# Attention plus routed experts on one core: indirect transfers tied to TensorE's probability transpositions, normalised rows moved to the expert buffers' memory, weights loaded ahead of small vectors

### What is the reference?

```
# x: (1, 2048, 256), 16 query heads in 4 groups (one K/V head each), D = 128
xn = layernorm(x)
# attention on xn: q, gate, k, v = xn @ w_qkv.T
q = rope(layernorm(q)); k = rope(layernorm(k))
attn = softmax(causal(q @ k.T / sqrt(D)))
a = ((attn @ v) * sigmoid(gate)) @ w_o.T
# experts on xn: top 2 of 8
top_vals, top_idx = top_k(xn @ w_router, 2)
y = sum over the two experts e of softmax(top_vals)[e] * (relu(xn @ w_fc[e])**2 @ w_proj[e])
return x + a + y
```

### What does the change do?

Four things change.

1. Each of the 32 scatters waits, beside its data, until TensorE has done probability step 20 + 3n (n = 0 to 31); each of the 32 gathers until step 440 + 3n. The adds of the gathered rows get due times that go along with this.
2. `xn` gets memory under the expert buffers instead of under K and V. So the V tile 8 no longer waits for the scatters; the first load of expert weights does.
3. In the start, the identity (64 KB) has a load and a semaphore of its own, and the loads are issued in the order x part 0, identity, the two weight blocks (640 KB each), x part 1, layernorm vectors, angles, mask and router constants, x parts 2 and 3.
4. The scheduler takes the begin of each tile from a table of 129 numbers (`BEGIN`) instead of a formula, and new numbers in `DUE`; the evictions of the expert slots become due relative to when they are ready. So the order of the steps on every engine changes throughout the program, but not the steps themselves.

```diff
+SCATTER_AT, SCATTER_EVERY = 20, 3
+GATHER_AT, GATHER_EVERY = 440, 3
+MOE_EVICTS = ("xs_hi", "xs_lo", "square", "hid_hi", "hid_lo", "y_take")
-DUE = {"start": 25.18, "per_step": 1.16, "per_chunk": 0.51, "per_tile": 3.1, "scale": 1.0, "qkv": -45.57,
...
+BEGIN = [31.0, 35.87, 39.38, 44.76, 50.46, 60.0, 57.39, 64.88, 73.6, 79.05, 83.36, 92.74, 102.49, 111.92,
...
+DUE = {"qkv": -45.53, "rope": -9.65, "turn": -85.23, "v_lo": -233.02, "gate": 4.17, "inv": 9.78,
+       "turn_gate": 11.61, "og": 6.12, "out": 20.62, "out_add": -2.3, "scores": -12.06, "max": -6.43,
+       "exp": 23.64, "prob_step": 1.94, "pv": 7.88, "p_hi": -64.18, "p_lo": 0.95, "moe": 351.6,
+       "moe_step": 36.21, "moe_evict": -8.47, "route": 31.35, "scatter": 120.53, "next_w": -28.2, "wo": 125.84,
+       "comb": 192.56, "window": 0.02}
...
     for q in range(4):
         add("sp", ("x_load", q), 0.5, [], 0, 512)
         if q == 0:
-            add("sp", ("const_load",), 2.0, [], 0, 190)
+            add("sp", ("ident_load",), 0.5, [], 0, 64)
             add("sp", ("w_load", 0, 0), 0.5, [], 0, 640)
             add("sp", ("w_load", 0, 1), 0.5, [], 0, 640)
+        if q == 1:
+            add("sp", ("ln_load",), 2.0, [], 0, 260)
             add("sp", ("angle_load", 0, 0), 0.5, [], 0, 64)
-            add("sp", ("ln_load",), 2.0, [], 0, 260)
-            add("sp", ("angle_load", 0, 1), 0.5, [], 0, 64)
+            add("sp", ("const_load",), 1.5, [], 0, 130)
+    add("sp", ("angle_load", 0, 1), 0.5, [], 0, 64)
...
-            add("pool sc", ("scatter", t, j), 1.27, [("route_c",), ("fill", FILLS - 1)], DUE["scatter"] + DUE["scatter_step"] * (2 * t + j), 2.0)
+            add("pool sc", ("scatter", t, j), 1.27, [("route_c",), ("fill", FILLS - 1), ("turn_probs", *prob_steps[SCATTER_AT + SCATTER_EVERY * (2 * t + j)])],
+                DUE["scatter"], 2.0)
...
-            add("act QKV", ("kv_take", g, t), 0.48, [("KV", g, t), ("pv", g - 1, T - 1, 1, t // 2) if g else None,
-                                                     ("scatter", T - 1, 1) if n_t == T // 2 else None],
+            add("act QKV", ("kv_take", g, t), 0.48, [("KV", g, t), ("pv", g - 1, T - 1, 1, t // 2) if g else None],
...
-        add("sp moe", ("fc_load", m), 1.2, [("pj_lo", m - 1) if m else ("route_c",)], at - 12, 3.0)
+        add("sp moe", ("fc_load", m), 1.2, [("pj_lo", m - 1) if m else ("scatter", T - 1, 1)], at - 12, 256)
...
-            add("pool ga", ("gather", t, j), 1.27, [("y_store", NSLOT - 1), free if j == 0 else None], at, 2.0)
+            tile = prob_steps[GATHER_AT + GATHER_EVERY * (2 * t + j)]
+            add("pool ga", ("gather", t, j), 1.27, [("y_store", NSLOT - 1), ("turn_probs", *tile), free],
+                begin[tile[0], tile[1], tile[2]], 2.0)
+        add("dve comb", ("comb", t), 1.05, [("gather", t // 4 * 4 + 3, 1)], begin[tile[0], tile[1], tile[2]] + DUE["comb"])
...
-            key = (now if start <= now + DUE["window"] else start, due[step])
+            when = due[step]
+            if step[0] in MOE_EVICTS:
+                when = start + DUE["moe_evict"]
+            key = (now if start <= now + DUE["window"] else start, when)
...
-        with nc.sbuf_tensor("xn_rows", [P, 4, 2, S // 2], F32) as xn_rows:
-            pass
+        with nc.sbuf_tensor("xn", [P, T, C], F32) as xn:
+            pass
         expert_raw = sb("expert_raw", [P, CT, C])
...
                     w.wait_ge(xs_filled, 16 * FILLS)
-                    pool.indirect_dma_start(xs, bass.IndirectOffsetOnAxis(place[:, j, t:t + 1], 0), xn[t], None)\
+                    w.wait_ge(pt_filled, SCATTER_AT + SCATTER_EVERY * (2 * t + j) + 1)
+                    pool.indirect_dma_start(xs, bass.IndirectOffsetOnAxis(place[:, j, t:t + 1], 0), xn[:, t, :], None)\
...
                 elif kind == "gather":
                     t, j = a
                     w.wait_ge(y_stored, 16 * NSLOT)
+                    w.wait_ge(pt_filled, GATHER_AT + GATHER_EVERY * (2 * t + j) + 1)
...
-                    if (g, t) == (0, T // 2):
-                        w.wait_ge(scattered, 16 * 2 * T)
```

More of the change, by code:

```diff
@@ L91, in due_times @@
 def due_times():
-    begin, now = {}, DUE["start"]
+    begin = {}
     for g in range(G):
@@ L96, in due_times, with prob_order @@
             for p in range(HG // 2):
[L97 to L100, removed]
-    return begin
+                begin[g, t, p] = BEGIN[(g * T + t) * 2 + p]
+    for g in range(G):
+        begin[g, T, 0] = begin[g, T, 1] = begin[g + 1, 0, 0] if g + 1 < G else BEGIN[-1]
+    return begin
+def prob_order():
+    return [(g, t, p, i) for g in range(G) for t in range(T) for p in range(HG // 2) for i in range((t + 2) // 2)]
 def program_steps():
     begin = due_times()
-    steps, prob_steps = [], []
+    steps, prob_steps = [], prob_order()
+    prob_number = {step: n for n, step in enumerate(prob_steps)}
     def add(queue, step, cost, needs, due, lands=0.0):
@@ L123, in program_steps @@
         if q == 0:
-            add("sp", ("const_load",), 2.0, [], 0, 190)
+            add("sp", ("ident_load",), 0.5, [], 0, 64)
             add("sp", ("w_load", 0, 0), 0.5, [], 0, 640)
             add("sp", ("w_load", 0, 1), 0.5, [], 0, 640)
+        if q == 1:
+            add("sp", ("ln_load",), 2.0, [], 0, 260)
             add("sp", ("angle_load", 0, 0), 0.5, [], 0, 64)
-            add("sp", ("ln_load",), 2.0, [], 0, 260)
-            add("sp", ("angle_load", 0, 1), 0.5, [], 0, 64)
-    add("act consts", ("consts",), 0.9, [("const_load",)], 0)
+            add("sp", ("const_load",), 1.5, [], 0, 130)
+    add("sp", ("angle_load", 0, 1), 0.5, [], 0, 64)
+    add("act consts", ("consts",), 0.9, [("const_load",), ("ident_load",)], 0)
     add("dve wr", ("wr_lo",), 0.2, [("consts",)], 0)
@@ L140, in program_steps @@
             i = 2 * q + c
-            add("pe XT", ("XT", i), 0.44, [("norm", q), ("const_load",)], q)
+            add("pe XT", ("XT", i), 0.44, [("norm", q), ("ident_load",)], q)
             add("act XT", ("xT_hi", i), 0.48, [("XT", i)], q)
@@ L164, in program_steps @@
                 add("sp w", ("w_load", g, c), 0.45, [("w_low", g, c - 1) if c else ("wo_lo", g - 1)], at - 8, 640)
-            add("dve w", ("centre", g, c), 2.0, [("w_load", g, c)], at if g else 1.5)
+            add("dve w", ("centre", g, c), 2.0, [("w_load", g, c)], at if g else 0.5)
             add("act w", ("w_high", g, c), 1.15, [("centre", g, c)] +
                 [(kind, g - 1, T - 1) for kind in ("Q", "KV", "G") if g], at if g else 0)
-            add("dve w", ("w_low", g, c), 1.4, [("w_high", g, c)], at if g else 1.5)
+            add("dve w", ("w_low", g, c), 1.4, [("w_high", g, c)], at if g else 0.5)
         if g:
@@ L240, in program_steps @@
                     d = begin[g, t, p] + DUE["prob_step"] * i
-                    n = len(prob_steps)
-                    prob_steps.append((g, t, p, i))
+                    n = prob_number[g, t, p, i]
                     old_p = [prob_steps[n - k] if n >= k else None for k in (2, 3)]
@@ L277, in program_steps @@
     for t in range(T):
-        at = DUE["moe"] + DUE["moe_step"] * NSLOT + DUE["comb"] + DUE["comb_step"] * t
-        free = ("comb", t - 1) if t >= 4 and t % 4 == 0 else None
         for j in range(2):
-            add("pool ga", ("gather", t, j), 1.27, [("y_store", NSLOT - 1), free if j == 0 else None], at, 2.0)
-    for t in range(T):
-        at = DUE["moe"] + DUE["moe_step"] * NSLOT + DUE["comb"] + DUE["comb_step"] * t
-        add("dve comb", ("comb", t), 1.05, [("gather", t // 4 * 4 + 3, 1)], at + 14)
+            tile = prob_steps[GATHER_AT + GATHER_EVERY * (2 * t + j)]
+            free = ("comb", t - 1) if j == 0 and t >= 4 and t % 4 == 0 else None
+            add("pool ga", ("gather", t, j), 1.27, [("y_store", NSLOT - 1), ("turn_probs", *tile), free],
+                begin[tile[0], tile[1], tile[2]], 2.0)
+        add("dve comb", ("comb", t), 1.05, [("gather", t // 4 * 4 + 3, 1)], begin[tile[0], tile[1], tile[2]] + DUE["comb"])
     return steps
@@ L441, in build @@
         ogT_lo = sb("ogT_lo", [P, QW], F32R)
+        with nc.sbuf_tensor("xn", [P, T, C], F32) as xn:
+            pass
         expert_raw = sb("expert_raw", [P, CT, C])
+        rows = sb("rows", [P, 2, C])
+        feat_hi = sb("feat_hi", [P, CT, SLOT], F32R)
+        feat_lo = sb("feat_lo", [P, CT, SLOT], F32R)
         with nc.sbuf_tensor("gathered_rows", [P, 2, 4, C], F32) as gathered_rows:
@@ L449, in build @@
         pj_lo = sb("pj_lo", [P, CT, C], F32R)
-        rows = sb("rows", [P, 2, C])
-        feat_hi = sb("feat_hi", [P, CT, SLOT], F32R)
-        feat_lo = sb("feat_lo", [P, CT, SLOT], F32R)
         ident_f = sb("ident_f", [P, P])
@@ L480, in build @@
         wr_lo = sb("wr_lo", [P, CT, E], F32R)
-        xn = [xn_rows[:, t // 4, 1, (t % 4) * C:(t % 4 + 1) * C] for t in range(T)]
         mask_f = probs[:, 1, 0, 0:P]
@@ L518, in build @@
         x_in = [sem(f"x_in{q}") for q in range(4)]
```

(13 more changed lines are left out.)

### Where does the old version spend its time?

How to read it: one execution, slowest core, us unless ns; L and a number is a source line. 1 busy time by engine, 2 the same in 40 slices (tenths; PEclk the granted TensorE clock), 3 DMA queues, 4 the chain that set the end, 5 groups by cost and what they waited for, 6 DMA issues and landing times.

```text
span 1629.0 us, 30221 instructions
## 1 busy us (share of the span) xinstructions
PE 1549.9 (95%) x10845; PEld 1391.6 (85%) x10845; DVE 1317.2 (81%) x2872; ACT 1154.9 (71%) x3007; POOL 524.9 (32%) x725
## 2 busy tenths in 40 slices
PE   4797899999999999999999999999999999998998
PEld 2686788999888998899988988999988899887888
DVE  6885688778799988788779988877879998787875
ACT  3575676777778777777778777777777877655775
POOL 3576322211065332122036433221106533435200
PEclk9898999999999999999999999999999999999999
DMA  3312101100111001001010110010011100112000
GB/s 113 120 62 70 55 10 30 46 29 9 49 32 32 17 18 46 22 9 30 27 51 27 34 30 4 29 30 29 10 49 32 32 20 15 37 41 66 14 7 8
DMA packets 46646, 56.67 MB, mean 35 GB/s; under 512 B 4576, under 2 KB 43232, under 8 KB 46304
## 3 DMA queue, kind: packets, MB, share of 16 engines
q1 hardware_dynamic: 43424, 46.34, 9.3%
q0 software_dynamic: 3072, 8.39, 1.6%
HBM read 42.40 MB, written 18.35 MB: 37 GB/s over the span
## 4 chain that ended last, share of the span: by engine, by line
PE 77%; DVE 14%; ACT 5%; issue 2%; another core or an unknown queue 1%; DMA 1%; SPq 0%; ACTq 0%; DVEq 0%
PE bank L1197 41%; PE o_bank L1197 20%; PE pt_bank L1277 12%; DVE pT_lo L1128 2%; ACT probs L857 2%; PE bank L1249 1%; DVE neg_chunk_max L1116 1%; DVE t_same L1088 1%; PE bank L1298 1%; ACT pT_hi L876 1%; PE bank L1264 1%; DVE sumsq L1056 1%; DVE t_same L1084 1%; DVE neg_max L1113 1%
## 5 line engine op out<-in xcount | busy, mean ns | idle before, releaser
L857 ACT ACTIVATE probs<-bank,neg_max 128x512 f32<-128x512 f32 (+3 forms) x640 | 397.1, 630 | 96.1 <-DVE neg_max L1121 87.8
L1128 DVE TENSOR_TENSOR pT_lo<-pt_bank,pT_hi 128x512 fp32r<-128x512 f32 (+1 forms) x576 | 369.3, 655 | 103.9 <-ACT pT_hi L876 99.5
L876 ACT ACTIVATE pT_hi<-pt_bank 128x512 fp32r<-128x512 f32 (+1 forms) x576 | 327.4, 580 | 159.1 <-PE o_bank L1197 91.0
L1116 DVE TENSOR_REDUCE neg_chunk_max<-bank 128x1 f32<-128x512 f32 (+3 forms) x576 | 344.9, 616 | 88.9 <-PE bank L1197 67.8
L1197 PE MATMUL o_bank<-pT_hi,v_hi 128*128 128x256 f32 x1088 | 339.3, 312 | 8.0 <-ACT oT L888 7.8
L731 POOL TENSOR_TENSOR t_swap<-qk_raw,table_swap 128x256 f32<-128x256 f32 (+1 forms) x256 | 130.7, 543 | 640.2 <-ACT t_same L818 639.1
L1277 PE MATMUL pt_bank<-ident_f,probs 128*128 128x128 f32 x2176 | 320.5, 275 | 13.1 <-ACT probs L857 7.0
L1197 PE MATMUL o_bank<-pT_hi,v_lo 128*128 128x256 f32 x1088 | 309.0, 284 | 0.0
L1197 PE MATMUL o_bank<-pT_lo,v_hi 128*128 128x256 f32 x1088 | 308.4, 283 | 0.0
L1277 PEld LDWEIGHTS pt_bank<-ident_f,probs 128*128 128x128 f32 x2176 | 250.3, 141 | 35.4 <-DVE pT_lo L1128 12.5
L1197 PE MATMUL bank<-kT_hi,qT_hi 128*128 128x512 f32 (+3 forms) x640 | 249.3, 390 | 4.6 <-ACT probs L857 2.6
(11 more groups left out here) (168 smaller groups left out, 3026.7 us busy)
## 6 DMA issues: line engine op xcount, KB each, us to landing
rows<-xs SPq DMA_DIRECT2D x23, 256.0 KB, 2.7
expert_raw<-in_w_fc SPq DMA_DIRECT2D x23, 256.0 KB, 2.9
expert_raw<-in_w_proj SPq DMA_DIRECT2D x23, 256.0 KB, 2.7
yb<-rows SPq DMA_DIRECT2D x23, 256.0 KB, 2.1
xs<-in_x SPq DMA_DIRECT2D x11, 512.0 KB, 4.8
w_raw<-in_w_in SPq DMA_DIRECT2D x7, 640.0 KB, 4.0
angles<-in_cos_sin SPq DMA_DIRECT2D x64, 64.0 KB, 2.3
acc<-in_x SPq DMA_DIRECT2D x4, 512.0 KB, 10.4
```

The lines of the kernel that those rows point to most:

```text
L857: act.activation(probs[:, u, h % 2, c * CHUNK:c * CHUNK + width], bank("scores", g, t, h, c)[:, 0:width], ACT.Exp, bias=neg_max[:, u, h % ...
L876: act.activation(pT_hi[:, n % PT_RING, 0:width], pt_bank[n % 2][:, 0:width], ACT.Copy)\
L1116: dve.tensor_reduce(neg_chunk_max[:, u, h % 2, c:c + 1], scores, AX.X, ALU.max, negate=True)\
L1128: dve.tensor_tensor(pT_lo[:, n % PT_RING, 0:width], pt_bank[n % 2][:, 0:width], pT_hi[:, n % PT_RING, 0:width].bitcast(F32), ALU.subtract) ...
```

### How long did it take before?

| | |
|---|---|
| time, median of 3 runs (lowest to highest) | 1626.57 us (1625.99 to 1628.03) |
| the profiled execution: own time, span | 1630.84 us, 1629.0 us |
| granted TensorE clock, mean | 0.986 |
| TensorE busy | 1549.9 us, 95% of the span |
| VectorE busy | 1317.2 us, 81% |
| ScalarE busy | 1154.9 us, 71% |
| GpSimd busy | 524.9 us, 32% |

### What was expected?

The prediction took TensorE to bound the kernel, with gains only in the start and the two stretches with indirect transfers. Its terms, 12 + 9 + 2 - 1 = 22 us off, gave 1604 us, range 1588 to 1622.

### What happened to the run time?

The kernel now needs 2.3% less time.

The changed kernel takes 1589.54 us (median of 4, 1587.55 to 1591.74), against 1626.82 us before (median of 4): a ratio of 0.9771, 95% interval 0.9754 to 0.9788, so 37.3 us less. The profiled executions differ by more, 1629.0 and 1585.7 us of span, since the one of after is the fastest of its four and the one of before took 1630.84 us, more than any of its four.

A forecast was written before the change was run, and what follows sets the result against it.

The forecast's parts named there:

- GpSimd holds the rotation: Scatter stretch: 32 scatters, each holding GpSimd 0.96 us, sit in the stream that must also deliver every tile's rotation.
- 12 us back in the scatter stretch, 9 us in the gather stretch: Spreading scatters and freeing V tile 8 returns 12 of 18 us; spreading gathers and starting them earlier returns 9 us.
- 2 us from loading the weights first: Kernel start: loading weights ahead of the small vectors brings 2 us; data and VectorE stay the limit there.
- the new order elsewhere costs nothing to 3 us: Rest of the kernel: new order loses nothing to 3 us, since GpSimd waits in order for TensorE; 1 us in the sum.
- The feared reverse: GpSimd's head transfer waits repeatedly, next rotation behind it: 64 waits of 0.3 us, about 1640 us; chance of slower 0.09.

### Why was the prediction right, and where it was wrong?

**The main cause.** Runs of indirect transfers that GpSimd issued back to back, up to 13 at 1.27 us each, made the results of TensorE reach ScalarE and VectorE late, with waits of up to 6.5 us for results that TensorE had finished, and TensorE then stood for the buffers that these should have freed. Replacing all 64 transfers by ordinary GpSimd products of about the same length, in the same order, took the kernel before from 1627.6 to 1596.8 us, 30.8 us less, beside 37.3 us for the whole change. Putting only the gathers back into four runs of 8 took the changed kernel from 1589.5 to 1615.6 us. The change still makes all 64 transfers, nearly all of them spaced, with 1.6 us of such waits left out of 37.8. The scatters alone were not put back into runs in the changed kernel; for them the cause rests on the products in their place and on the spacing under the old due times, which let TensorE work 59.5 of 60 us in 120 to 180 us (45.9 before). What inside the chip delays the completions, these runs do not show; they show what it is not: not the bytes of the scatters (a quarter of them in each: 1628.0 against 1627.5 us), and not the wait of a V tile for the last scatter (without it 1634.6 us).

**The forecast as a whole.** It said faster, 1604 us, within 1588 to 1622; measured 1589.5 us, near the lower end. It was right that TensorE bounds the kernel and on which stretches would be mended: those where TensorE stood still beside indirect transfers. The gain was short by 15 us, and the number came into the range although the mechanism behind it was wrong; that it did so is in part luck.

**Step: GpSimd holds the rotation.** The prediction took the loss of the two stretches for an in-order stream: while 32 scatters hold GpSimd, the next tile's rotation is late. This step is wrong. With GpSimd held 16 us in one piece by products instead of transfers, TensorE was busy 59.1 of 60 us in 120 to 180 us. The hint was in the waits of the kernel before: ScalarE and VectorE had waited 37.8 us for releasers that the profile could not name, only between 90 and 180 us and between 1400 and 1500 us, for results of TensorE that were already there; none of these waits was for the rotation. The Trainium skill, page "SBUF — State Buffer", section "Who interferes with whom", states that DMA never contends with a compute engine. The bytes agree with it: a quarter of them in each scatter changed nothing. Taken as a rule that transfers cost the other engines no time, it fails here: the 64 transfers cost this kernel 30.8 us against products in their place, and the measurement decides. Whether a port of SBUF has a part in it, no run shows.

**Step: 12 us back in the scatter stretch, 9 us in the gather stretch.** Both were sized too low. The losses themselves were read rightly, about 18 us in the two worst 20 us pieces of the first and 13.5 us in the second, but a third of each was left to stay, without a reason given. Measured: all 14.1 us of standing in 120 to 180 us went, and 6.4 us at clock 0.86 besides, 20.5 us; in 1400 to 1500 us 10.7 us and 2.7 us at clock 0.97, 13.4 us. The late completions were seen only in runs, and spacing took nearly the whole loss away, not a part. In the kernel before the granted clock fell to 1.2 GHz, half of full, after the stops (mean 0.81 and 0.83 in the two worst 20 us pieces); in the changed kernel, where TensorE no longer stops there, it stays at 2.4 GHz, 1.00, in both stretches.

**Step: 2 us from loading the weights first.** Not confirmed and not excluded. TensorE stood 6.8 us less in the first 120 us, 3.5 us of it by the order of the loads, the rest without it; with the old order put back the whole kernel took 1589.8 us, no difference to within about 3 us.

**Step: the new order elsewhere costs nothing to 3 us.** This was right for the quiet stretches: from 180 to 1200 us TensorE stood 10.6 us instead of 9.1. But the prediction treated the new table as incidental, and it was needed: with spacing and memory alone, under the old due times, the kernel took 1627.5 us, no gain. The scatter stretch was mended, but TensorE stood 7.8 us more from 180 to 800 us, where the late expert slots bunched, and the gathers, ready only at 1410 us, ran back to back again. There only 1.9 us were waits without a named releaser; two of the largest stops, 2.0 and 2.2 us, came behind eight adds of gathered rows that VectorE did in one piece of over 4 us.

**The feared reverse**, that GpSimd waits for TensorE at the head of its stream with a rotation behind it: it did wait, 82.8 us in 24 waits ahead of the scatters, and none of it reached TensorE, which stood 0.1 us from 120 to 400 us. The 1640 us given for this case do not follow from 64 waits of 0.3 us, which are 19 us: with the whole gain lost they make 1646 us, with the gain kept 1623 us.

### What carries over to other kernels?

Where transfers are issued by GpSimd in runs, look at what the consumers of TensorE's results waited for, not only at GpSimd's own stream; here the waits with no named releaser lay in the runs and went with the transfers. To tell a held queue from a disturbance by what is in it, replace the work by plain work of the same length at the same places. A pacing wait tied to progress spaces only work whose data are there in time: move the work that feeds it as well.

### What was not expected of the hardware?

- In runs of indirect transfers at 1.27 us each, ScalarE and VectorE waited up to 6.5 us for results that TensorE had finished, often up to the run's end; single transfers at the same 0.96 to 1.01 us did nothing of the kind. The longest such wait was 1.6 us in a run of 5 gathers that the changed kernel still has from 1349.8 us, 3.9 us in a run of 8, and 6.5 and 6.0 us in runs of 12 and 13 scatters. Length is not all: under the old due times two runs of 8 gathers cost one such wait of 1.9 us between them. ScalarE's results were not late for VectorE: inside the run of 13 it started 0.03 us after ScalarE's end.
- The hold of GpSimd by a transfer does not depend on its bytes: 0.962 us with 128 rows of 1 KB and with 128 rows of 256 B. The Trainium skill, page "Perfetto Trace Analysis", section "DMA Instruction — SWDGE (GPSIMD)", says that the end reported for such an instruction is that of writing the descriptors, not of moving the data; the trace agrees, as the reported time stays the same with a quarter of the data.
- 64 holds of GpSimd by plain products, up to 16 us in one piece and 80.1 us of busy time in all, left TensorE standing 0.9 us in 120 to 180 us and 2.9 us in 1400 to 1500 us: the rotation had that much slack.
